# Cross-attention with an expert layer on one core: another order of the last three groups

## The chip, the cores and the metric

The kernel runs on one core of one Trainium2 chip. The metric is the time of one execution on the device in microseconds (us); lower is better. Times are medians over several executions. The profile is of one further execution.

## The reference

The input `x` is 8 batches of 128 tokens of 256 values, with a context of the same shape and integer positions. Everything is fp32.

```python
x = x + xattn(layernorm(x), ctx, pos, itok)      # 16 query heads, 4 key/value heads, head size 128
x = x + ffn(layernorm(x))                        # 8 experts of 16 units, the best 2 of each token

# xattn: keys are the 128 context tokens and the 128 tokens themselves (256 keys)
q = rope(rms_norm(x @ Wq.T) * q_norm_w)
k = rope(rms_norm(kv_in @ Wk.T) * k_norm_w);  v = kv_in @ Wv.T
probs = softmax(q @ k.T / sqrt(128));  out = (probs @ v) @ Wo.T
# ffn
weights = softmax(x @ router_w.T);  gate = weights * top2_mask
out = sum_e gate[e] * (silu(x @ down_w[e].T) @ up_w[e])
```

## The kernel before, in words

The work is cut into 32 groups: 8 batches with 4 key heads each, where one key head serves 4 query heads (`REP`). Group g belongs to batch g // 4 (`b`) and key head g % 4 (`s`). Each engine has its own program, and semaphores tie them together. Each program is a sequence of slots: slot n carries the scores of group n, the queries of group n + 1, the values and the output projection of group n - 1, and pieces of the key/value work of the next batch and of the expert layer of the batch before. Slots 9 to 24 are a loop, the others are written out. Within a slot the order on each engine is fixed by hand, and an engine that waits for a semaphore holds everything behind it in its program.

Precision is kept by splitting: a fp32 tile is stored as a rounded high part and a low part. ScalarE copies the high part out of PSUM (`copy`), VectorE subtracts it to get the low part (`low`), and `three` makes three matmuls (high times low, low times high, high times high). In the profile such triples are the lines 1072, 1073 and 1074, every transposition by TensorE ("flip") is line 1077, every low part line 722, every high part line 533.

The path of one group:

1. TensorE projects the queries into `ps_q`. VectorE multiplies with the tables (`q_products`, line 751). GpSimd adds the rotated halves (`q_add`, lines 259 and 260) into `qrot`. ScalarE squares the heads in place in `ps_q` (`q_squares`), and GpSimd makes the scale from the sums with an addition and a power (`q_scale`, line 427).
2. `q_flip` transposes `qrot` into `ps_tr`; `q_high` and `q_low` split it into `qT_hi` and `qT_lo`.
3. `scores` fill `ps_s`, two heads to a bank. VectorE takes the maxima and multiplies with the scale (`sbias`); ScalarE makes the exponentials with their sums.
4. The probabilities are scaled: heads 0 and 1 by VectorE, 2 and 3 by GpSimd (`scale_probs`); in the last group all four by VectorE, head by head. `p_flip` transposes each pair, `p_high` and `p_low` split it.
5. `values` writes the attended tokens into `ps_att`, which is the bank `ps_pT1` that the second `p_flip` also writes. ScalarE and VectorE split it (`aT_hi`, `aT_lo`), `output` projects it and adds it up in `ps_o`.

The end, slots 31 to 36: `last_group` scores 31, makes the values of 30, flips 31 and projects 30 in two halves, with 12 flips of the identity as filler (`keep_busy`). VectorE makes the high part of the attended 30 itself there. `last_attention` makes the values of 31 in pairs of heads (`values_pair`, into the score banks), adds the residual, runs 4 filler flips and projects. Then the last batch goes through the second layer norm: statistics and centring (`last_tokens`, lines 1002 to 1006), flips and the copy `x2T`, one matmul group for router and experts (`ffn_in_w`, line 1342), and `last_gates`: the logit maximum (line 956) and bias, ranking, exponential and tanh on ScalarE, silu, the gating product (line 1057), a flip, the output matmul and the store. The expert layer of the batch before runs in slots 30 to 32.

Of the kernel before, what the change touches and what calls it, by code (L numbers as in the profile page):

```python
# [9 lines left out]
ALU = mybir.AluOpType  # L10
# [35 lines left out]
def xattn_ffn(nc, x_d, ctxT_d, pos_d, w_d, norm_d, ffn_in_d, up_d, out_d):  # L46
# [22 lines left out]
    with ExitStack() as ctx:  # L69
# [95 lines left out]
        last_rec = sb("last_rec", [P, REP])  # L165
        lbias = sb("lbias", [P, 1])
# [14 lines left out]
        ps_att = ps_pT[1]  # L181
# [48 lines left out]
        s_y, s_out = sem("y_in_psum"), sem("out_made")  # L230

# [140 lines left out]
        def _(pool):  # L372
# [156 lines left out]
        def _(act):  # L529
# [59 lines left out]
            def att_high(g, n):  # L589
                act.wait_ge(s_att, g)  # L590
                if whole_att(n):
# [39 lines left out]
            def slot(g, n):  # L631
                s, b, p = flags(n)
                if n == GROUPS - 1:
                    return last_group(g)
                if n == GROUPS:
                    for j in range(2):
                        act.wait_ge(s_att, g + j)
                        copy(aT_hi[:, head_pair(j), :].rearrange("p h n -> p (h n)"),
                             ps_s[j][:, 0:2 * P]).then_inc(s_ahi, 1)
                    gated(g)  # L640
# [25 lines left out]
                if n + 1 < GROUPS:  # L666
# [28 lines left out]

            def last_group(g):
                for h in range(REP):
                    if h % 2 == 0:
# [12 lines left out]
        def _(dve):  # L711
# [120 lines left out]
            def slot(g, n):  # L832
                s, b, p = flags(n)
                if n == GROUPS - 1:
                    return last_group(g)
# [104 lines left out]
            def att_low(g):  # L940
                dve.wait_ge(s_ahi, g - KV)
                low(aT_lo[:, :, :].rearrange("p h n -> p (h n)"), ps_att[:, :],
# [10 lines left out]
            def logit_bias(g):  # L953

                dve.wait_ge(s_h, g)
                v_.tensor_reduce(lmax[:, 0:1], ps_kv[:, 0:NE], AX.X, ALU.max, negate=True).then_inc(s_lmax, KV)
                v_.tensor_copy(logits[:, :], ps_kv[:, 0:NE])
# [4 lines left out]
            def last_group(g):  # L962
                first = g - KV + 1
                for t in range(2):
                    dve.wait_ge(s_score[t], g + 1)
                    v_.tensor_reduce(smax[:, head_pair(t)], ps_s[t][:, :].rearrange("p (h n) -> p h n", h=2),
                                     AX.X, ALU.max, negate=True).then_inc(s_max[t], 1)
                dve.wait_ge(s_qscale, g + 1)
                for t in range(2):
                    dve.wait_ge(s_max[t], g + 1)  # L970
                    v_.tensor_tensor(sbias[:, head_pair(t)], smax[:, head_pair(t)], qscale[:, head_pair(t)],
                                     ALU.mult).then_inc(s_bias[t], 1)
                logit_bias(first)
                dve.wait_ge(s_att, g)
                v_.tensor_copy(aT_hi[:, :, :].rearrange("p h n -> p (h n)"), ps_att[:, :]).then_inc(s_ahi, 1)
                att_low(g)
                for h in range(REP):
# [6 lines left out]
                    if h > 0:  # L984
                        gate_step(first, h - 1)
                p_low(g, 0)
                p_low(g, 1)

            def last_attention(g):
                for j in range(2):  # L990
                    dve.wait_ge(s_ahi, g + j - KV)
                    pair = head_pair(j)
                    low(aT_lo[:, pair, :].rearrange("p h n -> p (h n)"), ps_s[j][:, 0:2 * P],
                        aT_hi[:, pair, :].rearrange("p h n -> p (h n)")).then_inc(s_alo, 1)
                    if j == 0:
                        silu(g - KV)
# [3 lines left out]
            def last_tokens(g):  # L1000
# [5 lines left out]
                v_.tensor_scalar(xn2[:, :], ps_o[:, 0:D], mv[:, 1, 0:1], None, ALU.subtract).then_inc(s_xn2, KV)  # L1006
# [4 lines left out]
            def last_gates(g):  # L1011
                logit_bias(g)
# [25 lines left out]
            def gate_step(g, step):  # L1038


                if step > 0:
                    dve.wait_ge(s_f, (g - KV) * 2 + min(step, KV))
# [9 lines left out]
                if step == 3:  # L1052
                    v_.reciprocal(lrec[:, :], lsum[:, :])
                    v_.scalar_tensor_tensor(gate[:, :], rank[:, :], 1.5, lexp[:, :],
                                            ALU.is_lt, ALU.mult).then_inc(s_f, 1)
                if step == 4:
                    v_.tensor_tensor(act_g[:, :, :], silu2[:, :, :],
                                     gate[:, :].unsqueeze(2).to_broadcast([P, NE, NI]), ALU.mult).then_inc(s_gate, KV)
                if step == 5:
                    v_.tensor_tensor(y_scale[:, :], lrec[:, :], half_rstd[:, :], ALU.mult).then_inc(s_f, KV)  # L1060
# [6 lines left out]
        def _(pe):  # L1067
# [93 lines left out]
            def values(g, p, s):  # L1161
# [3 lines left out]
                for t in range(2):  # L1165
                    ins = three(ps_att[:, :], v_hi[p][:, t, cols], v_lo[p][:, t, cols], pT_hi[:, t, :],
# [11 lines left out]
            def output(g, s, heads=range(REP)):  # L1178
                for h in heads:
                    cols = slice(h * D, (h + 1) * D)  # L1180
                    ins = three(ps_o[:, 0:D], aT_hi[:, h, :], aT_lo[:, h, :], w_hi[:, wO + s, cols],
# [18 lines left out]

            def last_group(g, p):
                scores(g, p, KV - 1)
                values(g - 1, p, KV - 2)
                keep_busy(12, ps_tr)
                p_flip(g, 0)
                pe.wait_ge(s_alo, g - KV)
                output(g - 1, KV - 2, range(2))
                p_flip(g, 1)
                output(g - 1, KV - 2, range(2, REP))

            def last_attention(g, p):
                for j in range(2):
                    values_pair(g - 1, p, KV - 1, j)
# [7 lines left out]
                experts_out(g)  # L1221


# [19 lines left out]
            def slot(g, n):  # L1243
                s, b, p = flags(n)
                nxt = b + 1 < B
                if n == GROUPS - 1:
                    return last_group(g, p)
                if n == GROUPS:
                    return last_attention(g, 1 - p)
                if n < GROUPS:  # L1250
# [3 lines left out]
                if s == 2 and 1 <= b <= B:  # L1254
                    pe.wait_ge(s_xn2, g - s)
# [129 lines left out]
```

## Time and profile before

| | us |
|---|---|
| median of 3 executions | 335.93 |
| lowest, highest | 335.61, 337.05 |
| the profiled execution, its own time | 337.07 |
| the span of its profile | 335.3 |
| TensorE, VectorE, ScalarE, GpSimd busy | 314.3, 284.4, 240.9, 230.0 |

The span runs from the first to the last instruction of the profile; the time of the execution also holds what lies around it. Busy times are sums over the whole span, and a matmul counts as busy from its issue to its modelled end, so that overlapping matmuls hide short pauses.

### The profile page before, as it was taken

The page shows a single profiled execution, that of the slowest core. Times are in us where ns is not written, and L with a number is a line of the kernel's source. Part 1 is how long each engine was busy: PE and PEld are TensorE (multiplying, and loading weights), DVE is VectorE, ACT ScalarE, POOL GpSimd, SP SyncE. Part 2 cuts the span into 40 slices and gives each one's busy share as a digit, 9 for nine tenths or more (in the row PEclk, how much of TensorE's full clock was granted, in tenths as well). Part 3 has the DMA queues.
Part 4 walks back from the last instruction along what each step waited for, and adds up shares of the span by engine and source line. Part 5 has one row for each costly group of instructions (what it writes and reads, how often), then busy time and mean ns, then how long its engine had stood idle before and what let it go on. Part 6 is the DMA issues. An engine that isn't in the chain of part 4 may idle for free.

```text
span 335.3 us, 6634 instructions
## 1 busy us (share of the span) xinstructions
PE 314.3 (94%) x1932; PEld 266.7 (80%) x1932; DVE 284.4 (85%) x618; ACT 240.9 (72%) x875; POOL 230.0 (69%) x348
## 2 busy tenths in 40 slices
PE   7995999979999999999999999999999999889984
PEld 6464777757888898888888898889888888777872
DVE  4999787689888998899889998899889988977763
ACT  2794776957876887877776787688787777667631
POOL 4799668777786878857794778577785786335300
PEclk9997899999999999999999999999999999999999
DMA  7415011000000010001000010001000100001000
GB/s 255 173 40 188 9 64 63 2 14 16 20 1 2 17 50 0 1 18 48 2 0 3 16 47 0 0 16 47 0 0 0 33 2 0 2 0 33 2 0 31
DMA packets 6793, 10.18 MB, mean 30 GB/s; under 512 B 880, under 2 KB 5360, under 8 KB 6768
## 3 DMA queue, kind: packets, MB, share of 16 engines
q1 hardware_dynamic: 6480, 9.62, 8.5%
q10 hardware_dynamic: 288, 0.26, 0.2%
q8 instruction: 11, 0.18, 0.2%
q14 instruction: 14, 0.11, 0.1%
HBM read 8.83 MB, written 1.05 MB: 29 GB/s over the span
## 4 chain that ended last, share of the span: by engine, by line
PE 67%; DVE 12%; ACT 12%; issue 5%; POOL 0%; DVEq 0%; ACTq 0%
PE ps_tr L1077 7%; PE ps_pT L1077 7%; PE ps_o L1072 4%; PE ps_s L1072 4%; ACT probs L651 4%; PE ps_s L1074 4%; PE ps_s L1073 4%; PE ps_o L1074 4%; PE ps_o L1073 4%; PE ps_pT L1074 3%; PE ps_q L1074 3%; PE ps_q L1072 3%; PE ps_q L1073 3%; PE ps_pT L1073 3%; PE ps_pT L1072 3%
## 5 line engine op out<-in xcount | busy, mean ns | idle before, releaser
L651 ACT ACTIVATE probs<-ps_s,sbias,qscale 128x256 f32<-128x256 f32 x124 | 68.7, 562 | 45.3 <-DVE sbias L854 45.3
L259 POOL TENSOR_TENSOR qrot<-qprod 128x256 f32<-128x256 f32 x31 | 22.9, 738 | 42.6 <-DVE qprod L751 42.5
L722 DVE TENSOR_TENSOR pT_lo<-ps_pT,pT_hi 128x512 fp32r<-128x512 f32 x64 | 43.6, 685 | 8.1 <-ACT pT_hi L533 8.0
L1077 PE MATMUL ps_pT<-ident,probs 128*128 128x128 f32 x256 | 39.7, 278 | 5.7 <-DVE probs L885 4.6
L533 ACT ACTIVATE pT_hi<-ps_pT 128x512 fp32r<-128x512 f32 x64 | 38.3, 601 | 8.6 <-PE ps_pT L1077 8.6
L1077 PEld LDWEIGHTS ps_pT<-ident,probs 128*128 128x128 f32 x256 | 31.0, 142 | 13.1 <-DVE probs L885 5.1
L847 DVE TENSOR_REDUCE ps_o<-ps_s 128x2 f32<-128x512 f32 x62 | 40.1, 688 | 0.5 <-PE ps_s L1074 0.4
L1072 PE MATMUL ps_s<-kT_lo,qT_hi 128*128 128x256 f32 x128 | 39.1, 306 | 1.4 <-DVE qT_lo L722 1.0
L751 DVE TENSOR_TENSOR qprod<-ps_q,q_tab 128x1024 f32<-128x1024 f32 x32 | 39.1, 1221 | 1.4 <-PE ps_q L1097 0.5
L722 DVE TENSOR_TENSOR qT_lo<-ps_tr,qT_hi 128x512 fp32r<-128x512 f32 x31 | 21.4, 691 | 19.3 <-ACT qT_hi L533 18.7
L549 ACT ACTIVATE ps_q<-ps_q 128x128 f32<-128x128 f32 x128 | 35.4, 281 | 2.9 <-DVE qprod L751 2.9
L463 POOL TENSOR_TENSOR probs<-probs,rsums_pool 128x512 f32<-128x512 f32 x31 | 32.9, 1061 | 6.5 <-DVE rsums_pool L1029 6.4
L1074 PE MATMUL ps_s<-kT_hi,qT_hi 128*128 128x256 f32 x128 | 36.3, 283 | 0.0
L1073 PE MATMUL ps_s<-kT_hi,qT_lo 128*128 128x256 f32 x128 | 36.2, 283 | 0.0
L427 POOL TENSOR_TENSOR qscale<-qve,neg_half 128x4 f32<-128x4 f32 x32 | 33.0, 1032 | 2.5
L1072 PE MATMUL ps_o<-w_lo,aT_hi 128*128 128x256 f32 x112 | 34.2, 305 | 0.0
L1074 PE MATMUL ps_o<-w_hi,aT_hi 128*128 128x256 f32 x112 | 31.5, 281 | 0.0
L1073 PE MATMUL ps_o<-w_hi,aT_lo 128*128 128x256 f32 x112 | 31.5, 281 | 0.0
L1072 PEld LDWEIGHTS ps_s<-kT_lo,qT_hi 128*128 128x128 f32 x128 | 24.6, 192 | 2.6 <-DVE qT_lo L722 1.8
L1072 PE MATMUL ps_pT<-pT_lo,v_hi 128*128 128x512 f32 x62 | 25.3, 408 | 1.3 <-DVE pT_lo L722 1.3
L549 ACT ACTIVATION_READ_ACCUMULATOR ps_q<-ps_q 128x1 f32 x128 | 25.4, 199 | 0.0
L651 ACT ACTIVATION_READ_ACCUMULATOR probs<-ps_s,sbias,qscale 128x1 f32 x124 | 24.7, 199 | 0.0
(189 smaller groups left out, 988.1 us busy)
## 6 DMA issues: line engine op xcount, KB each, us to landing
w_raw<-in_weights SPq DMA_DIRECT2D x9, 512.0 KB, 4.5
x_ln<-in_x SPq DMA_DIRECT2D x8, 128.0 KB, 2.0
x_res<-in_x SPq DMA_DIRECT2D x8, 128.0 KB, 2.0
out<-later_tokens SPq DMA_DIRECT2D x8, 128.0 KB, 1.9
ctx_raw<-in_ctxT SPq DMA_DIRECT2D x6, 128.0 KB, 2.1
w_raw<-in_weights SPq DMA_DIRECT2D x2, 256.0 KB, 3.7
ffn_in_w<-in_experts_in SPq DMA_DIRECT2D x1, 136.0 KB, 3.5
ctx_raw<-in_ctxT ACTq DMA_DIRECT2D x1, 128.0 KB, 2.4
```

The source lines that it names most:

```text
L427: g_.tensor_tensor(dst, var, neg_half[:, 0:cols], ALU.pow).then_inc(done, step)
L463: g_.tensor_tensor(probs[:, 2:4, :], probs[:, 2:4, :], rsums_pool[:, :].unsqueeze(2).to_broadcast([P, 2, KEYS]), ALU.mult).then_inc(s_pn_p ...
L533: return a_.activation(dst, src, ACT.Copy)
L549: ins = a_.activation(head, head, ACT.Square, accum_out=ss[:, h:h + 1])
L651: ins = a_.activation(probs[:, h, :], ps_s[h // 2][:, (h % 2) * KEYS:(h % 2 + 1) * KEYS], ACT.Exp, bias=sbias[:, h:h + 1], scale=qscale[:, ...
L722: return v_.tensor_tensor(dst, src, hi.bitcast(F32), ALU.subtract)
L751: return v_.tensor_tensor(out[:, :, :, :], src, by, ALU.mult)
L847: v_.tensor_reduce(smax[:, 2 * t:2 * t + 2], ps_s[t][:, :].rearrange("p (h n) -> p h n", h=2), AX.X, ALU.max, negate=True).then_inc(s_max[ ...
L1072: t_.matmul(out, l_hi, r_lo, start=first, stop=False)
L1073: t_.matmul(out, l_lo, r_hi, start=False, stop=False)
L1074: return t_.matmul(out, l_hi, r_hi, start=False, stop=last)
L1077: return t_.matmul(out, src, ident[:, :], is_transpose=True, start=True, stop=True)
```

## The change

From slot 30 on, the programs are written anew:

- TensorE, slot 30: scores, flips of the centred tokens, queries of 31, values of 29 into the key bank `ps_kv`, flips of the queries of 31, both flips of the probabilities of 30, then at once the scores of 31, then the projection of 29 and the expert matmuls.
- TensorE, slots 31 and 32: values of 30 into the query bank `ps_q`, both flips of 31, the projection of heads 0 and 1 of group 30; values of 31 in pairs, heads 2 and 3 of group 30, residual, projection of 31. The filler flips are gone.
- VectorE: the queries of 31 are rotated by VectorE instead of GpSimd. The low parts of the probabilities of 30 come behind the maxima of 31, whose result has a tile of its own (`last_max`). The logit bias of batch 6 comes between the two low parts of 31, and its ranking behind them.
- ScalarE: the high part of the queries of 31 comes before their squares; it makes the high part of the attended 30 (before: VectorE). The attended 31 is kept in `qT_hi` and `qT_lo`.
- The last batch: it is centred, flipped and copied in two halves of 128 columns; the router's matmuls go to a bank of their own (`ps_s1`) ahead of the experts', with a semaphore of their own.
- In every slot with gates: the reciprocal of the sum of the exponentials stands behind the gating product instead of ahead of the gate.

```diff
+        last_max = sb("last_max", [P, REP])
-        ps_att = ps_pT[1]
+        ps_att, ps_att_last = ps_pT[1], ps_q
# GpSimd
+                if n == GROUPS - 2:
+                    scale_probs(g)
+                    q_scale(g + 1)
+                    return
# ScalarE, slot
+                if n == TAIL_TO - 3:
+                    return last_tokens_across(g - s)
+                if n == TAIL_TO - 2:
+                    return last_experts_act(g - s)
...
-                if n + 1 < GROUPS:
+                if n == GROUPS - 2:
+                    q_high(g + 1)
+                    q_squares(g + 1)
+                elif n + 1 < GROUPS:
...
+            def last_tokens_across(g):
+                for t in range(DT):
+                    act.wait_ge(s_x2Tps, g - 2 + 2 * t)
+                    copy(x2T[:, t, :], (ps_tr, ps_s[0])[t][:, 0:P]).then_inc(s_x2T, 2)
...
             def last_group(g):
...
+                act.wait_ge(s_att, g)
+                copy(aT_hi[:, :, :].rearrange("p h n -> p (h n)"), ps_att_last[:, :]).then_inc(s_ahi, 1)
                 p_high(g, 0)
                 p_high(g, 1)
-                experts_act(g - KV + 1)
# VectorE
+            def before_last(g, p):
+                maxima(g, smax)
+                q_products(g + 1, p)
+                dve.wait_ge(s_qprod, g + 2)
+                rotate(v_, qrot, qcos, qsin).then_inc(s_qrot, 1)
+                reciprocals(g, 0)
+                reciprocals(g, 1)
...
+                q_low(g + 1)
+                att_low(g, ps_kv)
+
+            def last_group(g):
+                first = g - KV + 1
+                maxima(g, last_max)
+                p_low(g - 1, 0)
+                p_low(g - 1, 1)
                 for h in range(REP):
...
-                    if h > 0:
-                        gate_step(first, h - 1)
+                att_low(g, ps_att_last)
                 p_low(g, 0)
+                logit_bias(first)
                 p_low(g, 1)
+                dve.wait_ge(s_lbias, first)
+                for step in range(3):
+                    gate_step(first, step)
...
-                v_.tensor_scalar(xn2[:, :], ps_o[:, 0:D], mv[:, 1, 0:1], None, ALU.subtract).then_inc(s_xn2, KV)
+                for t in range(DT):
+                    cols = slice(t * P, (t + 1) * P)
+                    v_.tensor_scalar(xn2[:, cols], ps_o[:, cols], mv[:, 1, 0:1], None,
+                                     ALU.subtract).then_inc(s_xn2, 2)
...
                 if step == 3:
-                    v_.reciprocal(lrec[:, :], lsum[:, :])
...
                 if step == 4:
...
+                    v_.reciprocal(lrec[:, :], lsum[:, :]).then_inc(s_f, 1)
# TensorE
+            def before_last(g, p, s):
+                scores(g, p, s)
+                x2_flips(g - s)
+                queries(g + 1, p, s + 1)
+                values(g - 1, p, s - 1, ps_kv)
+                pe.wait_ge(s_x2T, g - s)
+                q_flip(g + 1)
+                p_flip(g, 0)
+                p_flip(g, 1)
+                scores(g + 1, p, s + 1)
+                pe.wait_ge(s_alo, g - KV)
+                output(g - 1, s - 1)
+                experts_in(g - s)
+
             def last_group(g, p):
-                scores(g, p, KV - 1)
-                values(g - 1, p, KV - 2)
-                keep_busy(12, ps_tr)
+                pe.wait_ge(s_qsq, g + 1)
+                values(g - 1, p, KV - 2, ps_att_last)
                 p_flip(g, 0)
+                p_flip(g, 1)
                 pe.wait_ge(s_alo, g - KV)
                 output(g - 1, KV - 2, range(2))
-                p_flip(g, 1)
-                output(g - 1, KV - 2, range(2, REP))
 
             def last_attention(g, p):
                 for j in range(2):
                     values_pair(g - 1, p, KV - 1, j)
+                output(g - 2, KV - 2, range(2, REP))
                 pe.wait_ge(s_xres, 16 * B)
                 t_.matmul(ps_o[:, 0:D], ident[:, :], x_res[:, :], start=False, stop=False)
-                keep_busy(4, ps_tr)
                 for j in range(2):
                     pe.wait_ge(s_alo, g + j - KV)
-                    output(g - 1, KV - 1, range(2 * j, 2 * j + 2))
+                    output(g - 1, KV - 1, range(2 * j, 2 * j + 2), qT_hi, qT_lo)
...
+            def last_experts_in(g):
+                pe.wait_ge(s_silu, g - KV)
+                for t in range(DT):
+                    pe.wait_ge(s_xn2, g - 2 + 2 * t)
+                    flip((ps_tr, ps_s[0])[t][:, 0:P], xn2[:, t * P:(t + 1) * P]).then_inc(s_x2Tps, 2)
+                for t in range(DT):
+                    pe.wait_ge(s_x2T, g - 2 + 2 * t)
+                    ins = t_.matmul(ps_s[1][:, 0:NE], x2T[:, t, :], ffn_in_w[:, t, 0:NE],
+                                    start=t == 0, stop=t == DT - 1)
+                ins.then_inc(s_last_logits, g)
+                for t in range(DT):
+                    ins = t_.matmul(ps_kv[:, NE:NE + EI], x2T[:, t, :], ffn_in_w[:, t, NE:NE + EI],
+                                    start=t == 0, stop=t == DT - 1)
+                ins.then_inc(s_h, KV)
```

## Rows read from the trace of the kernel before

**Rows 1.** Windows of the whole core: length, busy us and instructions, clock.

```profile
core 0: us, PE busy (x) PEld busy (x) DVE busy (x) ACT busy (x) POOL busy (x), PEclk, DMA share, GB/s
24.00:28.00 4.00, 1.89 (x7) 0.92 (x6) 4.00 (x5) 2.42 (x10) 3.86 (x4) 1.00 0.62 219
...
30.00:32.00 2.00, 1.73 (x9) 1.66 (x9) 2.00 (x4) 0.56 (x4) 2.00 (x4) 0.50 0.15 55
...
316.00:320.00 4.00, 2.88 (x24) 2.50 (x23) 3.63 (x16) 2.60 (x9) 0.00 (x0) 1.00 0.00 0
```

**Rows 2.** Timeline, 307 to 319: start, us, engine, line, operation, count, idle before.

```profile
307.94 1.23 DVE L751 TENSOR_TENSOR qprod<-ps_q,q_tab 128x1024 f32<-128x1024 f32 x1 [0.32 <-PE ps_q L1074]
...
310.80 0.63 PE L1077 MATMUL ps_tr<-ident,qrot 128*128 128x128 f32 x4
...
311.46 0.60 ACT L533 ACTIVATE qT_hi<-ps_tr 128x512 fp32r<-128x512 f32 x1
...
311.89 1.02 POOL L427 TENSOR_TENSOR qscale<-qve,neg_half 128x4 f32<-128x4 f32 x1
...
312.09 0.69 DVE L722 TENSOR_TENSOR qT_lo<-ps_tr,qT_hi 128x512 fp32r<-128x512 f32 x1 [1.07 <-ACT qT_hi L533]
...
312.70 0.68 DVE L722 TENSOR_TENSOR pT_lo<-ps_pT,pT_hi 128x512 fp32r<-128x512 f32 x1
...
313.51 0.37 PE L1072 MATMUL ps_s<-kT_lo,qT_hi 128*128 128x256 f32 x1
...
315.00 0.39 PE L1072 MATMUL ps_pT<-pT_lo,v_hi 128*128 128x512 f32 x1
...
316.02 0.17 DVE L956 TENSOR_REDUCE lmax<-ps_kv 128x1 f32<-128x8 f32 x1
...
316.61 0.69 DVE L975 CAST aT_hi<-ps_pT 128x512 fp32r<-128x512 f32 x1
...
318.09 0.21 ACT L700 ACTIVATION_READ_ACCUMULATOR probs<-ps_s,sbias,qscale 128x1 f32 x1
```

**Rows 3.** Timeline of VectorE near the start: the first queries.

```profile
15.42 0.43 DVE L259 TENSOR_TENSOR later_tokens<-qprod 128x256 f32<-128x256 f32 x1
15.76 0.42 DVE L260 TENSOR_TENSOR later_tokens<-qprod 128x256 f32<-128x256 f32 x1
```

**Rows 4.** Timeline, 322 to 326: the last group's values and projection.

```profile
322.26 0.38 PE L1072 MATMUL ps_s<-pT_lo,v_hi 128*128 128x256 f32 x1
...
323.05 0.59 PE L1215 MATMUL ps_o<-x_res,ident 128*128 128x256 f32 x2
...
323.48 0.60 PE L1077 MATMUL ps_tr<-ident 128*128 128x128 f32 x4
...
323.84 0.36 PE L1072 MATMUL ps_o<-w_lo,aT_hi 128*128 128x256 f32 x1
...
325.61 0.43 DVE L1002 BATCH_NORM_STATS2 bn<-ps_o 128x6 f32<-128x256 f32 x1 [0.92 <-PE ps_o L1074]
```

**Rows 5.** Timeline, 326 to 332: the last batch's expert layer.

```profile
326.44 0.48 DVE L1006 TENSOR_SCALAR later_tokens<-ps_o,mv 128x256 f32<-128x256 f32 x1
...
326.98 0.44 PE L1077 MATMUL ps_tr<-ident,later_tokens 128*128 128x128 f32 x2 [0.17 <-DVE later_tokens L1006]
...
327.51 0.38 ACT L533 ACTIVATE x2T<-ps_tr 128x256 f32<-128x256 f32 x1 [1.52 <-PE ps_tr L1077]
...
328.04 0.70 PE L1342 MATMUL ps_kv<-ffn_in_w,x2T 128*128 128x136 f32 x4 [0.63 <-ACT x2T L533]
...
328.85 0.17 DVE L956 TENSOR_REDUCE lmax<-ps_kv 128x1 f32<-128x8 f32 x1 [0.93 <-PE ps_kv L1342]
...
330.16 0.29 DVE L1034 SCALAR_TENSOR_TENSOR silu<-htanh,ps_kv 128x128 f32<-128x128 f32 x1
...
330.36 0.15 DVE L1053 RECIPROCAL lrec<-lsum 128x1 f32<-128x1 f32 x1
...
331.12 0.30 PE L1077 MATMUL ps_tr<-ident,act_g 128*128 128x128 f32 x1 [1.07 <-DVE act_g L1057]
...
331.52 0.28 ACT L533 ACTIVATE agT<-ps_tr 128x128 f32<-128x128 f32 x1 [1.47 <-PE ps_tr L1077]
```

More of the change, by code:

```diff
@@ L590, in att_high @@
                 act.wait_ge(s_att, g)
+                if n == GROUPS - 2:
+                    copy(aT_hi[:, :, :].rearrange("p h n -> p (h n)"), ps_kv[:, :]).then_inc(s_ahi, 1)
+                    return
                 if whole_att(n):
@@ L637, in slot @@
                         act.wait_ge(s_att, g + j)
-                        copy(aT_hi[:, head_pair(j), :].rearrange("p h n -> p (h n)"),
+                        copy(qT_hi[:, head_pair(j), :].rearrange("p h n -> p (h n)"),
                              ps_s[j][:, 0:2 * P]).then_inc(s_ahi, 1)
+                    experts_act(g - KV)
                     gated(g)
@@ L694, in experts_act, with last_experts_act @@
                               scale=half_rstd[:, 0:1]).then_inc(s_lact, KV)
+            def last_tokens_across(g):
+                for t in range(DT):
+                    act.wait_ge(s_x2Tps, g - 2 + 2 * t)
+                    copy(x2T[:, t, :], (ps_tr, ps_s[0])[t][:, 0:P]).then_inc(s_x2T, 2)
+            def last_experts_act(g):
+                act.wait_ge(s_lbias, g)
+                act.wait_ge(s_half, g)
+                a_.activation(lexp[:, :], ps_s[1][:, 0:NE], ACT.Exp, bias=lbias[:, 0:1], scale=rstd[:, 1:2],
+                              accum_out=lsum[:, 0:1])
+                act.wait_ge(s_h, g)
+                a_.activation(htanh[:, :, :].rearrange("p e i -> p (e i)"), ps_kv[:, NE:NE + EI], ACT.Tanh,
+                              scale=half_rstd[:, 0:1]).then_inc(s_lact, KV)
             def last_group(g):
@@ L833, in slot @@
                 s, b, p = flags(n)
+                if n == GROUPS - 2:
+                    return before_last(g, p)
                 if n == GROUPS - 1:
@@ L960, in logit_bias, with maxima @@
                 v_.tensor_tensor(lbias[:, :], lmax[:, :], rstd[:, 1:2], ALU.mult).then_inc(s_lbias, KV)
-            def last_group(g):
-                first = g - KV + 1
+            def maxima(g, top):
                 for t in range(2):
                     dve.wait_ge(s_score[t], g + 1)
-                    v_.tensor_reduce(smax[:, head_pair(t)], ps_s[t][:, :].rearrange("p (h n) -> p h n", h=2),
+                    v_.tensor_reduce(top[:, head_pair(t)], ps_s[t][:, :].rearrange("p (h n) -> p h n", h=2),
                                      AX.X, ALU.max, negate=True).then_inc(s_max[t], 1)
@@ L992, in last_attention @@
                     pair = head_pair(j)
[L993 to L996, printed above, removed]
+                    low(qT_lo[:, pair, :].rearrange("p h n -> p (h n)"), ps_s[j][:, 0:2 * P],
+                        qT_hi[:, pair, :].rearrange("p h n -> p (h n)")).then_inc(s_alo, 1)
+                silu(g - KV)
                 for step in (3, 4, 5):
@@ L1041, in gate_step @@
                 if step > 0:
-                    dve.wait_ge(s_f, (g - KV) * 2 + min(step, KV))
+                    dve.wait_ge(s_f, (g - KV) * 2 + step)
                 if step == 0:
@@ L1159, in p_flip, with values @@
                 ins.then_inc(s_pTps[j], 1)
-            def values(g, p, s):
+            def values(g, p, s, ps=ps_att):
                 cols = slice(s * HD, (s + 1) * HD)
@@ L1176, in experts_out, with output @@
                 t_.matmul(ps_q[:, 0:D], agT[:, :], up_w[:, :], start=True, stop=True).then_inc(s_y, KV)
-            def output(g, s, heads=range(REP)):
+            def output(g, s, heads=range(REP), a_hi=aT_hi, a_lo=aT_lo):
                 for h in heads:
                     cols = slice(h * D, (h + 1) * D)
-                    ins = three(ps_o[:, 0:D], aT_hi[:, h, :], aT_lo[:, h, :], w_hi[:, wO + s, cols],
+                    ins = three(ps_o[:, 0:D], a_hi[:, h, :], a_lo[:, h, :], w_hi[:, wO + s, cols],
                                 w_lo[:, wO + s, cols], s == 0 and h == 0, s == KV - 1 and h == REP - 1)
@@ L1254, in slot @@
                 if s == 2 and 1 <= b <= B:
-                    pe.wait_ge(s_xn2, g - s)
-                    for t in range(DT):
-                        ins = flip(ps_tr[:, t * P:(t + 1) * P], xn2[:, t * P:(t + 1) * P])
-                    ins.then_inc(s_x2Tps, KV)
+                    x2_flips(g - s)
                 if n + 1 < GROUPS:
```

45 lines of the change are left out of this document (31 added, 14 removed).

## The prediction

> **What bounds the kernel now.** I read the page first, then the timeline of the last 45 us engine by engine, because the edit touches only slots 30 to 36 (and, in all slots, the place of one tiny reciprocal). In the loop TensorE sets the pace. Past slot 30 no batch is left to prepare, and every engine waits in turn: in the four microseconds from 316 TensorE is busy for only 2.88 [rows 1], and those matmuls include idle-filling flips. So in the tail no engine's total matters. What matters is one chain of hand-overs, and I follow it in time.
>
> Before, it runs so [rows 2]: the query products of group 31 start at 307.94 on VectorE; GpSimd rotates them; the flips start at 310.80, the high part at 311.46, the low part at 312.09. That ends at 312.78, but the scores start only at 313.51, because in TensorE's queue the projection of group 29, the second flips of group 30 and the expert matmuls stand ahead. The step from 313.51 through scores and maxima to the end of the biases is 2.51 (VectorE is at the next thing, the logit maximum, at 316.02). The values of 30 start at 315.00 and can be read at 316.61, 1.61 later. Then come exponentials (the last sum ends at 318.30), scaling, flips, low parts, and the second values pair of 31 at 322.26. The residual follows at 323.05, flips that fill time at 323.48, the last projection at 323.84, the statistics at 325.61 [rows 4]. After that come centring, flips, experts, router and gates [rows 5].
>
> **The change, step by step.** Times are on the clock of the profiled execution; everything up to 307.94 is taken as unchanged.
>
> *Rotation.* The products start at 307.94 and last 1.23, so they end at 309.17. GpSimd's two instructions end with the flips at 310.80. On VectorE the same two shapes take 0.43 and 0.42 with 0.34 between starts [rows 3]: start 309.20, end 309.96. VectorE to TensorE is 0.06 (centring ends at 326.92, its flips start at 326.98 [rows 5]). So the flips start at 310.02, which is 0.78 earlier. The price lies on VectorE: reciprocals and scaling of group 30 come 0.8 later. That is hidden: their flips are now queued ahead of the scores, are ready near 310.8 and 311.3, and are issued by 311.9.
>
> *High and low query parts.* The same hand-overs as before, 1.29 from flips to low part: 311.31, end 312.00. ScalarE takes the high part before the squares, so it doesn't wait for them. VectorE's low part of the attended 29 follows and ends at 312.6. It reads the key bank, so the second flips of 30 no longer wait for that bank.
>
> *Scores of 31.* The projection of 29 and the expert matmuls are now behind them: they start at 312.06, against 313.51. VectorE is past the biases 2.51 later, at 314.57.
>
> *Values of 30.* Here the order costs. The low parts of the probabilities of 30 now stand behind the maxima on VectorE, and the values need both. Two low parts in a row start 0.61 apart [rows 2]: 314.57, 315.18, end 315.87. The values start at 315.93, 0.93 later than before. Ahead of them TensorE does scores (12 matmuls in 1.49, from 313.51 to 315.00), a projection as long, and the experts, up to about 315.4, so it is not late. The result can be read at 317.54 (+1.61).
>
> *Group 31.* ScalarE copies the attended 30 at 317.54, VectorE's low part follows 0.63 later (311.46 to 312.09), 318.17. Behind it are the first low part of 31 at 318.78, the logit bias at 319.39, the second low part at 319.79. For the three small instructions of the bias I take 0.40; before, they and a wait for the values fill 0.59, and without any wait they would be near 0.2. The second low part ends at 320.48, the second values pair starts at 320.54. Before: 322.26. Gain 1.72. Cover for the rest: the last exponential ends 2.28 after the biases [rows 2], at 316.85. VectorE has its scaling done near 317.8, and at the latest at 318.3 if each multiplication took the 0.48 of the centring row. It waits for 318.17 anyway.
>
> *Last projection.* From the second pair to the residual is 0.79 [rows 4]. In between come now the six matmuls of heads 2 and 3 of group 30: half of 1.49, so 0.74. Then the residual, 0.43 (323.05 to 323.48). The filler flips (0.36) are gone. Start 320.54 + 0.79 + 0.74 + 0.43 = 322.50, against 323.84. The high and low parts of the first pair are ready at about 321.5, of the second at 322.4. To the statistics 1.77 as before: 324.27 instead of 325.61. **Body: 1.34 us.**
>
> *Centring and flips in halves.* No row has this shape. The nearest from PSUM with 128 columns is 0.29, the next start 0.20 behind it [rows 5]; the ends are half and all of 0.48. I take 0.29. The second half then ends 0.49 after the start of the first, against 0.48, and its flip starts as the pair did. From the pair of flips to the expert matmuls is 1.06. One flip instead of two is 0.30 instead of 0.44, a copy of 128 columns 0.28 instead of 0.38: gain 0.23. The Trainium skill, Perfetto Trace Analysis, "Optimizing Scalar/DVE Operations", says that each VectorE instruction pays a fixed access cost, about 125 ns from PSUM, and that breaking work up helps only where it removes bubbles; by an estimate from it the second half ends 0.12 later and the whole gain would be 0.12 less.
>
> *Router apart from experts.* Before, the maximum waits for four passes over 136 columns: 0.81 from 328.04 to 328.85. Now, after the second copy, two passes over 8 columns remain. Two passes less of four that last 0.70 are 0.35 at most, and less because passes overlap: I take 0.27, and 0.05 more for narrow passes. Gain 0.32. The ends are 0 (a narrow pass costs as much and waits for the other tile's) and 0.5. The expert part, four passes or 0.70, ends behind the maximum but before the bias and the first activation are through, so it is hidden by about 0.3.
>
> *Reciprocal behind the gate.* 0.15 long, it leaves the way to the gating product: between 0 and 0.15, taken 0.07. In the loop it only changes place on the same engine: nothing. **End: 0.23 + 0.32 + 0.07 = 0.62 us.**
>
> *Sum.* 1.34 + 0.62 = 1.96 us. The profiled execution took 337.07, so it would take 335.11; the median shown is 1.14 lower, 335.93, and gives **334.0 us** (−0.6%). About 0.5%, 1.7 us, is what a measurement of this kernel can tell from no change; the forecast is only just beyond it.
>
> **The rivals.**
>
> *Only the body pays.* The halves save nothing, as each small instruction has its own fixed part and hand-over; or some hand-over of the body is 0.5 longer. For it: the terms of the end rest on shapes that no row shows. Against it: fewer columns stand between centring and maximum in every step. It gives 1.3 to 1.6, so 334.3 to 334.6. 28 in 100, with all partial outcomes to 335.2.
>
> *The biases of 31 wait for the scale.* ScalarE's squares come after the high part, from 311.2 on. Before, they lay between the end of the products, 309.17, and the high part at 311.46, so they last 2.29 at most; an attended copy of 0.6 and the last exponentials lie there too, so I take 1.25. Then they end at 312.45, and GpSimd's power 1.45 later (312.91 against 311.46 [rows 2]), at 313.9. The maxima end at about 314.35. The slack is 0.45; with the bound of 2.29 the power ends at 314.9, and everything behind the biases is 0.6 later: 334.6. This is a wait in the place of GpSimd's rotation. 7 in 100.
>
> *VectorE becomes the tail's bound at no gain.* It now carries rotation, maxima, two low parts, scaling and one more low part in one row, while the values of 30 start 0.93 later. If it stood also behind exponentials or the attended copy where I count overlap, the 1.3 would be eaten: 335.9. Against it: 0.4 us of idle time in front of the low part at 318.17. 8 in 100.
>
> *TensorE's clock falls.* The edit takes out the two places of filler flips around groups 31 and 32. Early in the kernel, after a stretch from 24 to 28 with TensorE busy for 1.89 of 4 us, the granted clock is 0.50 from 30 to 32, the 1.2 GHz level [rows 1]. At that level the matmuls on the path behind 317 (values 0.8, heads 0.7, residual 0.4, projection 1.7, experts) take about 4.5 us more: 338.5, slower. From a bit under half of them at the low level (2.0 us) the gain is gone. Against it: the fillers are 12 and 4 flips only, the new order leaves no gap over 0.7 before 324, and 2.88 of 4 busy keeps 1.00 now. The Trainium skill, TensorE: Matmul & The Clock Gate, "What's actually happening", has the low level as the default that activity lifts; by that rule, taking fillers out is a risk, and the early stretch of this trace agrees. 5 in 100.
>
> **How the numbers follow.** The forecast itself, 1.7 to 2.5 us of gain (333.4 to 334.25), has 48 in 100; a larger gain 4. So faster by over 0.5% 0.52, slower by over 0.5% 0.05, the rest 0.43. The range is 333.2 to 335.4: its lower end adds the far ends of the unseen shapes and 0.2 of run-to-run difference, its upper end takes in the partial gains.
>
> **What would show it.** VectorE's two rotation rows of 0.43 right behind the products and the flips 0.85 behind these; scores of 31 about 1.4 earlier; values of 30 later than before, released by VectorE's low part; the second values pair 1.7 earlier; statistics 1.3 earlier; from statistics to the gated product's flip 4.9 instead of 5.51. A granted clock under 1.00 behind 316, a bias released by GpSimd, or exponentials that release the low parts would make it wrong.

## The result and the profile after

The kernel after takes 334.24 us (median of 14 executions, 333.69 to 335.76), the kernel before 336.80 in the same session (14 executions, 335.5 to 337.25). The ratio is 0.9944 with a 95% interval of 0.9928 to 0.9959, that is 1.9 us less (1.4 to 2.4). The ratio and the two medians don't say the same: the medians are 2.56 us apart. Forecast were 334.0 us and 1.96 us.

The reason is that the executions of each kernel fall into two groups. Before, 5 of 14 lie from 335.50 to 335.93 and 9 from 336.73 to 337.25; after, 10 lie from 333.69 to 334.56 and 4 from 335.27 to 335.76. So the median of before is one of its upper group and that of after one of its lower group. The means of the lower groups are 1.59 us apart, those of the upper groups 1.51. This grouping was made with the results in hand, but the gaps between the groups are wide against what lies within them. One execution of the kernel with the end alone, below, took 439.62 us at a granted clock of 0.66 and is left out of its ratio.

The two profiled executions lie further apart than that, 337.07 and 333.91. So I don't compare their ends, but two stretches in each: from the start of the products of group 31 (VectorE, line 751 before, 783 after) to the last statistics, and from there to the flip of the gated product. Windows of the whole core after (length, busy us and instructions of TensorE, its weight loads, VectorE, ScalarE, GpSimd, granted clock):

```profile
core 0: us, PE busy (x) PEld busy (x) DVE busy (x) ACT busy (x) POOL busy (x), PEclk, DMA share, GB/s
24.00:28.00 4.00, 1.88 (x6) 0.81 (x5) 4.00 (x6) 2.66 (x10) 3.86 (x4) 1.00 0.54 194
...
30.00:32.00 2.00, 1.25 (x8) 0.84 (x8) 2.00 (x4) 1.00 (x7) 2.00 (x3) 1.00 0.14 55
...
316.00:320.00 4.00, 3.46 (x28) 3.04 (x27) 3.27 (x11) 1.96 (x4) 0.00 (x0) 1.00 0.00 0
```

Against [rows 1]: TensorE's clock did not fall at 30 us in this execution. In that of before it did. The products of group 31 start at 306.53 instead of 307.94, and nearly all of these 1.41 us arises between the products of group 1 and those of group 2 (from 28.11 to 38.01 before, from 28.37 to 36.89 after), far ahead of the edit. From group 3 to group 31 the two executions take 259.99 and 259.80; in the twelve experiments it is 259.78 to 259.98, so the loop is unchanged. The change is what comes behind. From 316 to 320 TensorE is now busy for 3.46 of 4 us, without the fillers; as the products start 1.41 us earlier, that window lies as much further along in the work.

The first stretch after, timeline:

```profile
306.53 1.23 DVE L783 TENSOR_TENSOR qprod<-ps_q,q_tab 128x1024 f32<-128x1024 f32 x1 [0.34 <-PE ps_q L1127]
...
307.79 0.43 DVE L261 TENSOR_TENSOR qrot<-qprod 128x256 f32<-128x256 f32 x1
...
308.13 0.42 DVE L262 TENSOR_TENSOR qrot<-qprod 128x256 f32<-128x256 f32 x1
...
308.69 0.63 PE L1130 MATMUL ps_tr<-ident,qrot 128*128 128x128 f32 x4 [0.81 <-DVE qrot L262]
...
309.36 0.60 ACT L539 ACTIVATE qT_hi<-ps_tr 128x512 fp32r<-128x512 f32 x1 [0.49 <-PE ps_tr L1130]
...
309.99 0.69 DVE L754 TENSOR_TENSOR qT_lo<-ps_tr,qT_hi 128x512 fp32r<-128x512 f32 x1 [0.64 <-ACT qT_hi L539]
...
310.73 0.38 PE L1125 MATMUL ps_s<-kT_lo,qT_hi 128*128 128x256 f32 x1 [0.22 <-DVE qT_lo L754]
...
311.44 1.01 POOL L429 TENSOR_TENSOR qscale<-qve,neg_half 128x4 f32<-128x4 f32 x1
...
313.07 0.28 DVE L1004 TENSOR_TENSOR sbias<-last_max,qscale 128x2 f32<-128x2 f32 x2
...
313.86 0.68 DVE L754 TENSOR_TENSOR pT_lo<-ps_pT,pT_hi 128x512 fp32r<-128x512 f32 x1
...
314.64 0.47 PE L1125 MATMUL ps_q<-pT_lo,v_hi 128*128 128x512 f32 x1 [0.32 <-issue]
...
316.32 0.60 ACT L539 ACTIVATE aT_hi<-ps_q 128x512 fp32r<-128x512 f32 x1 [0.77 <-PE ps_q L1127]
...
316.95 0.69 DVE L754 TENSOR_TENSOR aT_lo<-ps_q,aT_hi 128x512 fp32r<-128x512 f32 x1 [0.57 <-ACT aT_hi L539]
...
319.26 0.39 PE L1125 MATMUL ps_s<-pT_lo,v_hi 128*128 128x256 f32 x1
...
320.77 0.60 PE L1295 MATMUL ps_o<-x_res,ident 128*128 128x256 f32 x2
321.02 0.47 PE L1125 MATMUL ps_o<-w_lo,qT_hi 128*128 128x256 f32 x1
...
322.90 0.43 DVE L1052 BATCH_NORM_STATS2 bn<-ps_o 128x6 f32<-128x256 f32 x1 [0.45 <-PE ps_o L1127]
```

Read them against [rows 2] and [rows 4] as distances from the products:

| from the start of the products to | before | forecast | after |
|---|---|---|---|
| flips of the queries | 2.86 | 2.08 | 2.16 |
| scores of 31 | 5.57 | 4.12 | 4.20 |
| values of 30 | 7.06 | 7.99 | 8.11 |
| second values pair of 31 | 14.32 | 12.60 | 12.73 |
| last statistics | 17.67 | 16.33 | 16.37 |
| statistics to gated flip | 5.51 | 4.89 | 5.07 |

The values start later than before and the second pair earlier, as forecast. The sum of both stretches is 23.18 before and 21.44 after: 1.74 us less. What is left behind the gated flip takes 4.2 us in both. The second stretch:

```profile
323.72 0.61 DVE L1058 TENSOR_SCALAR later_tokens<-ps_o,mv 128x128 f32<-128x128 f32 x2
...
324.22 0.30 PE L1130 MATMUL ps_tr<-ident,later_tokens 128*128 128x128 f32 x1
...
324.48 0.30 PE L1130 MATMUL ps_s<-ident,later_tokens 128*128 128x128 f32 x1
...
324.87 0.28 ACT L539 ACTIVATE x2T<-ps_s 128x128 f32<-128x128 f32 x1
...
324.95 0.71 PE L1309 MATMUL ps_s<-ffn_in_w,x2T 128*128 128x8 f32 x4 [0.17 <-ACT x2T L539]
325.51 0.69 PE L1313 MATMUL ps_kv<-ffn_in_w,x2T 128*128 128x128 f32 x4
...
325.76 0.17 DVE L990 TENSOR_REDUCE lmax<-ps_s 128x1 f32<-128x8 f32 x1 [0.51 <-PE ps_s L1309]
...
327.53 0.29 DVE L1109 TENSOR_TENSOR act_g<-silu,gate 128x128 f32<-128x128 f32 x1
...
327.97 0.30 PE L1130 MATMUL ps_tr<-ident,act_g 128*128 128x128 f32 x1 [0.46 <-DVE act_g L1109]
```

From the centring to the maximum are now 2.04 us, against 2.41 in [rows 5]. The second flip does not start as the pair did: it comes 0.76 behind the start of the centring, the pair came at 0.54. What is earlier is the first matmul of the router, 1.23 instead of 1.60, because the first tile no longer waits for the second.

### The profile page after: what moved, and what is told of

The parts are those of the page before. It is cut to its first block, busy times and chain, and to the rows that moved or that the text cites. A ratio compares the mean times of both kernels' runs of the same rounds, so it can differ in the third digit from the quotient of the medians.

```text
span 332.2 us, 6610 instructions
## 1 busy us (share of the span) xinstructions
PE 310.8 (94%) x1920; PEld 262.7 (79%) x1920; DVE 284.3 (86%) x620; ACT 241.0 (73%) x877; POOL 228.2 (69%) x346
## 4 chain that ended last, share of the span: by engine, by line
PE 65%; ACT 13%; DVE 11%; issue 5%; POOL 0%; DVEq 0%; ACTq 0%
PE ps_tr L1130 7%; PE ps_pT L1130 6%; ACT probs L665 5%; PE ps_o L1125 4%; PE ps_s L1125 4%; PE ps_s L1127 4%; PE ps_s L1126 4%; PE ps_o L1127 4%; PE ps_o L1126 4%; PE ps_q L1125 3%; PE ps_q L1127 3%; PE ps_q L1126 3%; PE ps_pT L1127 3%; PE ps_kv L1127 3%; PE ps_kv L1126 3%
## 5 line engine op out<-in xcount | busy, mean ns | idle before, releaser
L261 POOL TENSOR_TENSOR qrot<-qprod 128x256 f32<-128x256 f32 x30 | 22.1, 738 | 38.5 <-DVE qprod L783 38.3
L1130 PE MATMUL ps_pT<-ident,probs 128*128 128x128 f32 x256 | 38.5, 274 | 4.4 <-DVE probs L919 3.9
L881 DVE TENSOR_REDUCE ps_o<-ps_s 128x2 f32<-128x512 f32 x60 | 38.7, 688 | 0.5 <-PE ps_s L1127 0.4
L1125 PE MATMUL ps_o<-w_lo,aT_hi 128*128 128x256 f32 x108 | 32.8, 304 | 0.6 <-DVE aT_lo L754 0.5
L1127 PE MATMUL ps_o<-w_hi,aT_hi 128*128 128x256 f32 x108 | 30.4, 282 | 0.0
L1126 PE MATMUL ps_o<-w_hi,aT_lo 128*128 128x256 f32 x108 | 30.3, 281 | 0.0
L1125 PE MATMUL ps_pT<-pT_lo,v_hi 128*128 128x512 f32 x58 | 23.8, 410 | 1.3 <-DVE pT_lo L754 1.3
```

Of the source, the lines that this page charges most:

```text
L881: v_.tensor_reduce(smax[:, 2 * t:2 * t + 2], ps_s[t][:, :].rearrange("p (h n) -> p h n", h=2), AX.X, ALU.max, negate=True).then_inc(s_max[ ...
L1125: t_.matmul(out, l_hi, r_lo, start=first, stop=False)
L1126: t_.matmul(out, l_lo, r_hi, start=False, stop=False)
L1127: return t_.matmul(out, l_hi, r_hi, start=False, stop=last)
L1130: return t_.matmul(out, src, ident[:, :], is_transpose=True, start=True, stop=True)
```

## The experiments

All stretches below are from the profile of the run named; (a) is from the start of the products of group 31 to the last statistics (17.67 before, 16.37 after), (b) from there to the gated flip (5.51 before, 5.07 after). Where a ratio to before is given, the kernel was also timed in 6 or 12 executions; the others have one execution, and nothing is read from its total.

**The order of the groups alone.**

```diff
# the kernel after, with the old end
-                for t in range(DT):
-                    cols = slice(t * P, (t + 1) * P)
-                    v_.tensor_scalar(xn2[:, cols], ps_o[:, cols], ...).then_inc(s_xn2, 2)
+                v_.tensor_scalar(xn2[:, :], ps_o[:, 0:D], ...).then_inc(s_xn2, KV)
...
-                if n == TAIL_TO - 3:
-                    return last_experts_in(g - s)      # likewise on ScalarE
...
-                logit_bias(g, ps_s[1], s_last_logits)
+                logit_bias(g)
...
                 if step == 3:
+                    v_.reciprocal(lrec[:, :], lsum[:, :])
```

> The kernel after with the last batch's end as before: centring, flips and copy whole, router and experts in one group, the reciprocal ahead of the gate. Two stretches are read: from the start of the products of group 31 to the last statistics (before 17.67 us, after 16.37), and from the statistics to the flip of the gated product (before 5.51, after 5.07). Theory (the gain is the sum of two independent parts, three quarters of it from the order of the groups): 16.4 and 5.5, ratio to before near 0.996. Rival (the order gains nothing that lasts, the end does it): a ratio of 0.998 or more.

Measured: (a) 16.37, (b) 5.50. Ratio to before 0.9946 (0.9927 to 0.9965), median 334.53. The rival is out.

**The end alone**, the same pieces put into the kernel before.

> The kernel before with only the end of the change: halves of 128 columns, router apart from experts, the reciprocal behind the gating product. Theory: the two stretches are 17.7 and 5.07 us, ratio near 0.9985, hardly to be told from 1. Rival (the end carries the gain): ratio 0.996 or less.

Measured: (a) 17.68, (b) 5.08; ratio 0.999 (0.9971 to 1.001). So the parts add up: 1.30 us from the order of the groups and 0.43 from the end, together 1.73 of the 1.74. The end alone can't be told from no change by the clock on the wall; in the profile it can.

**GpSimd rotates again.**

```diff
                 if n == GROUPS - 2:
+                    q_add(g + 1)
                     scale_probs(g)
...
-                dve.wait_ge(s_qprod, g + 2)
-                rotate(v_, qrot, qcos, qsin).then_inc(s_qrot, 1)
```

> The kernel after with the queries of group 31 rotated by GpSimd again, in front of its scaling. Theory: the rotation is on the path; the flips come 0.7 us later and so do scores, values and the end: first stretch 17.0 to 17.1 us instead of 16.37, ratio near 0.997. Rival (the scores of 31 are held by their place in TensorE's queue, not by the rotation; VectorE's later reciprocals cost as much as the rotation gives): first stretch within 0.2 us of 16.37.

```profile
306.64 1.23 DVE L784 TENSOR_TENSOR qprod<-ps_q,q_tab 128x1024 f32<-128x1024 f32 x1 [0.30 <-PE ps_q L1126]
307.95 0.72 POOL L261 TENSOR_TENSOR qrot<-qprod 128x256 f32<-128x256 f32 x1 [2.95 <-DVE qprod L784]
308.63 0.73 POOL L262 TENSOR_TENSOR qrot<-qprod 128x256 f32<-128x256 f32 x1
309.50 0.63 PE L1129 MATMUL ps_tr<-ident,qrot 128*128 128x128 f32 x4 [1.51 <-POOL qrot L262]
...
311.54 0.39 PE L1124 MATMUL ps_s<-kT_lo,qT_hi 128*128 128x256 f32 x1 [0.47 <-DVE qT_lo L755]
```

These rows of that run show the scores 4.90 behind the products instead of 4.20. (a) is 17.09, (b) 5.07; ratio 0.9975 (0.9958 to 0.9992). The rotation on VectorE is worth 0.72 us, over half of the first part.

**The old place of one projection.**

```diff
-                scores(g + 1, p, s + 1)
                 pe.wait_ge(s_alo, g - KV)
                 output(g - 1, s - 1)
+                scores(g + 1, p, s + 1)
```

> The kernel after with one thing of TensorE's old order: the projection of 29 again ahead of the scores of 31. Theory (the other half of the body's gain is the place of the scores in TensorE's queue): the projection waits for the low part of the attended 29, which VectorE now makes behind the low part of the queries, at 4.8 us after the products; the scores of 31 start 6.2 to 6.3 after the products instead of 4.20, and the first stretch is 18.2 to 18.5 us, longer than in the kernel before. Rival (the rotation alone makes the gain, the order none): scores late, but the first stretch within 0.5 us of 16.37.

```profile
312.52 0.39 PE L1125 MATMUL ps_o<-w_lo,aT_hi 128*128 128x256 f32 x1 [0.81 <-DVE aT_lo L754]
...
314.06 0.28 PE L1125 MATMUL ps_s<-kT_lo,qT_hi 128*128 128x256 f32 x1
```

The products start at 307.73 in this run: the projection waits for the low part of the attended 29 until 4.79, the scores start at 6.33, and (a) is 18.37, longer than before the change. VectorE's new order puts the low part of the attended 29 behind that of the queries, and that order pays only together with the scores ahead of the projection. The gains can't be added up: undoing the rotation costs 0.72 and undoing the place of the projection 2.00, more than the 1.30 of the whole. No run has the rotation on VectorE within the old order, so what it would give there is not shown. (b) came out at 5.64; see below.

**The 4 filler flips back** ahead of the last projection (`keep_busy(4, ps_tr)`).

> The kernel after with the 4 filler flips again ahead of the last projection. Theory (nothing is idle there, the clock holds without them): 0.36 to 0.44 us more in the first stretch, 16.75 to 16.8, and the granted clock is 1.00 in both. Rival (the fillers keep the clock): no loss, or a gain.

(a) is 16.80, 0.43 more, with the clock at 1.00 up to 326. That half of the expectation held. The other did not: in (b), which took 5.83 instead of 5.07, the clock fell. Windows of that run, then its filler flips ahead of the last gated flip, which are in both kernels, and the flip they hold up:

```profile
324.00:326.00 2.00, 1.70 (x11) 1.16 (x10) 1.39 (x6) 0.53 (x2) 0.84 (x3) 1.00 0.12 40
326.00:328.00 2.00, 2.00 (x12) 2.00 (x11) 1.66 (x10) 0.71 (x3) 0.00 (x0) 0.51 0.08 26
```

```profile
326.31 2.76 PE L1130 MATMUL ps_s<-ident 128*128 128x128 f32 x12
...
327.69 0.29 DVE L1109 TENSOR_TENSOR act_g<-silu,gate 128x128 f32<-128x128 f32 x1
...
328.88 0.42 PE L1130 MATMUL ps_tr<-ident,act_g 128*128 128x128 f32 x1
```

In the kernel after the clock holds, after a window in which TensorE is as busy (1.70 of 2 us), and the same 12 flips take 1.47 and are out of the way:

```profile
324.00:326.00 2.00, 1.70 (x11) 1.31 (x11) 1.38 (x6) 0.53 (x2) 0.74 (x2) 1.00 0.19 63
```

```profile
326.04 1.47 PE L1130 MATMUL ps_s<-ident 128*128 128x128 f32 x12
```

With the fillers back the gated product ends at 327.98, but its flip waits in TensorE's queue behind flips at the 1.2 GHz level until 328.88. That is 0.90 behind the product, where it is 0.15 in the kernel after. The projection-first run has the same in its (b): 12 flips in 2.70 us, clock 0.83 and 0.50 in the windows from 328 and 330.

**Halves without the router apart.** The matmuls of the kernel after, again in one group of 136 columns per tile.

> The kernel after with router and experts in one matmul group again; the halves stay. Theory (the halves save the wider copy and the second flip, 0.2 us; the router apart the rest): the stretch from statistics to gated flip is 5.2 us, against 5.07 after and 5.51 before. Rival (narrow passes last as long as wide ones, so that the router apart gives only the two passes it is ahead): 5.2 to 5.3. If the halves give nothing it is 5.4 or more.

```profile
325.32 0.61 DVE L1058 TENSOR_SCALAR later_tokens<-ps_o,mv 128x128 f32<-128x128 f32 x2
...
326.55 0.82 PE L1309 MATMUL ps_kv<-ffn_in_w,x2T 128*128 128x136 f32 x4 [0.17 <-ACT x2T L539]
...
327.47 0.17 DVE L990 TENSOR_REDUCE lmax<-ps_kv 128x1 f32<-128x8 f32 x1 [0.62 <-PE ps_kv L1309]
```

**The router apart without halves.**

> The kernel after with centring, flips and copy whole; the router stays apart. Theory: 5.25 to 5.3 us from statistics to gated flip, as four narrow passes stand behind the copy. Rival (the halves give nothing): 5.07, as in the kernel after.

```profile
323.41 0.48 DVE L1055 TENSOR_SCALAR later_tokens<-ps_o,mv 128x256 f32<-128x256 f32 x1
...
324.98 0.61 PE L1303 MATMUL ps_s<-ffn_in_w,x2T 128*128 128x8 f32 x4 [0.53 <-ACT x2T L539]
...
325.70 0.17 DVE L989 TENSOR_REDUCE lmax<-ps_s 128x1 f32<-128x8 f32 x1 [0.81 <-PE ps_s L1303]
```

From centring to maximum: 2.41 with neither, 2.15 with halves only, 2.29 with the router apart only, 2.04 with both. Halves are worth 0.26 (0.25 on top of the router), the router apart 0.12 (0.11). Four narrow passes last 0.61, four of 136 columns 0.70 [rows 5]. (b) is 5.18 and 5.33. The last is above the 5.25 to 5.3 expected, because the halves, which this kernel lacks, carry more than I had given them.

**One step further.** The first low part of the probabilities of 30 into VectorE's idle time ahead of the maxima, and the residual's matmul into TensorE's idle time ahead of the projection of 30.

```diff
# VectorE, last_group
+                p_low(g - 1, 0)
                 maxima(g, last_max)
-                p_low(g - 1, 0)
                 p_low(g - 1, 1)
...
# TensorE: from last_attention to last_group, behind p_flip(g, 1)
+                pe.wait_ge(s_xres, 16 * B)
+                t_.matmul(ps_o[:, 0:D], ident[:, :], x_res[:, :], start=False, stop=False)
                 pe.wait_ge(s_alo, g - KV)
                 output(g - 1, KV - 2, range(2))
```

> The kernel after with the residual's matmul moved into TensorE's idle time ahead of the projection of 30. Theory (TensorE's queue is the path from there to the statistics): first stretch 0.25 us shorter, 16.1. Rival (the high and low parts of the last attended pair release the last projection): no change.

```profile
317.19 0.60 PE L1288 MATMUL ps_o<-x_res,ident 128*128 128x256 f32 x2
...
320.97 0.28 PE L1125 MATMUL ps_o<-w_lo,qT_hi 128*128 128x256 f32 x1
```

(a) 15.95: 0.42 less, not 0.25. The projection now starts 14.26 behind the products (306.71 in this run) instead of 14.49, and takes 1.69 to the statistics instead of 1.88.

> The kernel after with one of the two low parts of the probabilities of 30 ahead of the maxima of 31. Theory (the values of 30 wait for two low parts behind the maxima): the values start 0.2 us earlier after the products, first stretch 16.2. Rival (exponentials of 31 are as close to the path): no change or 0.1 to 0.2 longer.

(a) 16.11, with the values 7.85 behind the products instead of 8.11.

> A step further than the kernel after: the first low part of the probabilities of 30 stands ahead of the maxima of 31 on VectorE, in an idle stretch of 0.47 us, and the residual's matmul stands in TensorE's idle time ahead of the projection of 30 instead of ahead of the last projection. Theory (the path runs through the two low parts of 30 and then through TensorE's queue): the first part gives 0.2, the second 0.25 us, first stretch near 15.9 us, ratio to before near 0.993. Rival (the exponentials, now later by 0.4, take over): first stretch 16.3 to 16.6.

(a) 15.66: both together are 0.71. Ratio 0.9916 (0.9897 to 0.9934), median 333.52. This further kernel was timed again beside the kernel after:

> The kernel after once more, beside the kernel with low part first and residual early, on the same chip. Theory: the stretches are 16.37 and 5.07 us again, as in its first profile; what differs between executions lies in the first 40 us. Ratio to before 0.994 to 0.995. Rival (the stretches change from run to run as the totals do): a first stretch more than 0.1 us off 16.37.

> The kernel with the low part first and the residual early once more, timed beside the kernel after on the same chip. Theory: first stretch 15.66 us again, 0.71 under the kernel after, and a median 0.7 us lower, ratio to before near 0.992. Rival (the first ratio was a matter of its runs): a ratio like that of the kernel after, 0.994 or more.

The kernel after: (a) 16.36, (b) 5.07, ratio 0.9931 (0.9910 to 0.9951), median 333.95. The further kernel: (a) 15.65, (b) 5.08, ratio 0.9933 (0.9907 to 0.9959), median 333.90. Both stretches repeat to 0.01 us in these two pairs of profiles. Over the four profiles whose work up to the statistics is that of the kernel after, (a) is 16.33 to 16.38 (the two with the end changed in part, the one with the old end, and this repeat). The times don't tell the two apart here: three of six executions of the further kernel were at 334.5 to 334.7 with a mean granted clock of 0.988 or 0.989, the other three at 332.9 to 333.3 with 0.994 to 0.998. All six of the kernel after were at 333.7 to 334.3 with 0.993 or more; against these the lower three are 0.8 us shorter, a choice made with the results in hand. So the 0.7 us are shown in the profile, and not by the medians.

## Why the prediction was right, and where not

**Size.** 1.96 forecast, 1.74 in the two stretches, 1.9 (1.4 to 2.4) in the times, 1.5 to 1.6 between like groups of executions. The median lies in the range, but that it comes within 0.3 us of 334.0 is in part luck: the sum started from 335.93, the median of three executions, and the larger sample of the same kernel has 336.80, from which the same sum gives 334.8. The 1.74 in the stretches is the number that doesn't depend on this.

**The body**, 1.34 forecast and 1.30 measured, went step by step as written. Rotation: 0.78 forecast, 0.72 by the run that undoes it. The hand-over from VectorE to TensorE took 0.14 (308.55 to 308.69), not the 0.06 of the centring row. The following steps are 0.08 to 0.13 later than forecast behind the products; values to attended copy took 1.68 instead of 1.61. That the values of 30 would be later than before, by the low parts that stand behind the maxima, was foreseen and holds: the run with one low part first got 0.26 back. The scale was ready at 312.45, the biases started at 313.07: the rival of a wait for GpSimd was not met. Nor was that of VectorE as the bound: it stands idle for 0.57 ahead of the low part of the attended 30, where the prediction had 0.4.

**The residual** was forecast at 0.43, the time from its start to that of the filler flips, and moved away it saves 0.42. The rows of the kernel after split this another way: 0.25 from its start to that of the projection, and 1.88 from there to the statistics where 1.77 was forecast. The first matmul of the projection lasts 0.47 behind the residual and 0.28 without it. My later expectation of 0.25 read only the distance of the starts. The four filler flips were put at 0.36 and cost 0.43 when they came back.

**The end** is where the prediction was off: 0.62 forecast, 0.44 measured. The step that missed is the pair of terms "centring and flips in halves" (0.23) and "router apart from experts" (0.32), together 0.55 against 0.37. Two things were wrong. The second half doesn't reach its flip at 0.55 but at 0.76 (the two halves last 0.61, not 0.49, and the hand-over takes 0.15, not 0.06). So the second tile gains nothing: its copy ends 1.43 behind the start of the centring, where the whole copy did at 1.45. And the two passes of the first tile, which now run before the second copy has ended and which I put down to the router, come with the halves: they work just as well with 136 columns. That is the 0.26 of the halves. What is left to the router is 0.12, of which 0.09 is the narrowness of its passes (0.61 for four against 0.70). I had 0.27 for two passes less, and this was counted to a cause that doesn't make it. The rule on fixed access costs (the Trainium skill, Perfetto Trace Analysis, "Optimizing Scalar/DVE Operations") agrees with this trace: two halves last 0.61 where the whole lasts 0.48, 0.13 for one more instruction. The estimate made from it in the prediction, a gain 0.12 smaller, did not come about, as the gain comes from the first tile and not from the second. The reciprocal gave 0.06 of 0.07: from the logit maximum to the gated flip it is 2.27 before and in the run with the old end, and 2.21 or 2.22 in every other run in which the clock held up to that flip.

**The clock** as a rival had the wrong place. Without the fillers around groups 31 and 32 nothing fell: the clock is 1.00 from 300 to 326 us in the profile of every changed kernel. It did fall ahead of the gated flip in two kernels, near the start of the remaining 12 filler flips in each, and cost 0.6 to 0.8 us. The Trainium skill (TensorE: Matmul & The Clock Gate, "What's actually happening") has the low level as the default that activity lifts. The traces show the two levels, 1.00 and 0.50, but not what decides between them at this place: from 322 to 324 and from 324 to 326 TensorE is busy for 1.48 and 1.70 of 2 us both in the kernel with the four fillers back, where the clock then falls to 0.51, and in the kernel after, where it stays at 1.00. Nor is it the place in the span alone. With the fillers back, the 12 flips start at 326.31; in the repeat of the kernel after they start at 326.36 and take 1.47 at full clock. So the cause of this fall is open, and with one profile of each of the two kernels it is not shown that their edits bring it on.

**What stays open.** How the 0.58 us that are left of the body beside the rotation divide over the other moves was not separated; the one move that was undone, the projection, costs more than that by itself. The 12 filler flips of slot 31 were not put back by themselves. And the early fall of the clock, near 28 to 36 us, comes and goes between executions: 1.4 us here, about as much as the body gains. Nothing in the edit touches it, and among the changed kernels some profiles show it (clock 0.50 from 30 to 34 us in the one with low part first) and some don't (1.00 in the one with the router apart and no halves). A short fall costs nothing there: in the repeat of the kernel after the clock is 0.50 from 28 to 30 and 1.00 again from 31, and the products of group 2 come 8.53 behind those of group 1, as with no fall (8.52); with the fall that lasts past 35 in the profile of before it was 9.90.

## What to carry to other kernels

In the drain of a pipeline, where no engine is full, follow the last item through every queue and let nothing stand ahead of it that has slack; here the faster engine for one hop was worth 0.72 us with the scores at the head of TensorE's queue, and with the old projection ahead of them the whole first stretch was longer than before the change. Splitting a step pays by what the next engine can start on the first part, not by a shorter second part. If two kernels differ by less than an early clock event costs, compare stretches from one landmark to another, which here repeated to within 0.05 us, and not whole executions.

## What the runs showed of the hardware

- Four fp32 passes over 8 columns took 0.61 us, four over 136 columns 0.70: between these two widths the number of passes counts, hardly their width.
- Filler flips cost when the clock has fallen: 12 took 1.47 us at a granted clock of 1.00 and 2.76 when it was 0.51, and the flip that mattered came 0.90 behind its product instead of 0.15.
- The two rotation instructions take 0.43 and 0.42 on VectorE, 0.72 and 0.73 on GpSimd, and GpSimd's hand-over to TensorE 0.14 (309.36 to 309.50), the same as VectorE's here (308.55 to 308.69).
- Centring 128x256 from PSUM took 0.48 us on VectorE, and 0.61 in two halves of 128 columns.
